# Extra identity products on TensorE around the long waits of an eight-stage kernel

## The diff under test

A new helper, `keep_busy`, multiplies the identity by itself `n` times into the first 128 columns of one PSUM bank. Nothing waits for these products by name and nothing reads them. Calls of it are put into PE's programs, each at a fixed place with a fixed count.

```diff
+def keep_busy(nc, T, bank, n):
+
+    for _ in range(n):
+        nc.tensor.matmul(T.PS[:, bank, 0:P], T.ident[:, :], T.ident[:, :], start=True, stop=True)
...
 # l0_attention, ahead of the turn of the group-normed rows
             pe.wait_ge(w_ready, 4)
+            keep_busy(nc, T, 7, 40)
...
 # l0_ffn, at its start, and after each of the eight projection steps
         def _(pe):
+            keep_busy(nc, T, 7, 14)
             pe.wait_ge(mask_in, 16)
...
                     if f == L0_FC - 1 and b % 2:
                         t.then_inc(proj_mm, 1)
+                keep_busy(nc, T, 7, 3 if f < L0_FC - 1 else 10)
...
 # l1_attention, at its start, after each of the first probe steps, and at its end
         def _(pe):
+            keep_busy(nc, T, 0, 24)
             for p in range(4):
...
             for m in range(probed(-1)):
                 probes(m)
+                keep_busy(nc, T, 6, 2)
...
             denominator(B * GROUPS - 1)
+            keep_busy(nc, T, 2, 18)
...
 # l1_ffn, at its start, and ahead of the turn of the routed products
         def _(pe):
+            keep_busy(nc, T, 7, 24)
             turn_xn(nc, pe, T, xn_ready, xn_turned)
...
             t.then_inc(low_mm, 1)
+            keep_busy(nc, T, 3, 22)
             for b in range(B):
                 pe.wait_ge(t_ready, b + 1)
...
 # the expert layers (l2_ffn and l3_ffn), at their start and at their end
         def _(pe):
+            keep_busy(nc, T, 7, 22)
             turn_xn(nc, pe, T, xn_ready, xn_turned)
...
             shared_pieces(before, pieces)
+            keep_busy(nc, T, 0, 12)
...
 # l3_attention, at its start, and around the last projection
         def _(pe):
+            keep_busy(nc, T, 0, 10)
             pe.wait_ge(wk_in, 16)
...
             project(B - 2)
+            keep_busy(nc, T, 0, 12)
             project(B - 1)
+            keep_busy(nc, T, 0, 18)
```

## The program it belongs to

```python
x = x + _L0_xattn_ref(_layernorm(x, axis=-1), ctx_2048, ctx_2048, ...)   # retention with a group norm
x = x + _L0_ffn_ref(_layernorm(x, axis=-1), w_fc, w_proj)                # fp8 grid, squared relu
x = x + _L1_xattn_ref(_layernorm(x, axis=-1), ctx_2048, mask, mask, ...) # 16 heads of 8, softmax
x = x + _L1_ffn_ref(_layernorm(x, axis=-1), weight, gate_w, A_w, B_w)    # 8 low-rank experts, top 2
x = x + _L2_xattn_ref(_layernorm(x, axis=-1), ctx_2048, Wq, Wk, Wv)      # 32 heads of 8
x = x + _L2_ffn_ref(_layernorm(x, axis=-1), w_router, wg, wu, wd, sg, su, sd)  # 8 experts, top 2, and 2 shared
x = x + _L3_xattn_ref(_layernorm(x, axis=-1), ctx_2048, mask2, ...)      # 16 heads of 16
x = x + _L3_ffn_ref(_layernorm(x, axis=-1), gate_w, w_gate, w_up, w_down, ...) # 8 experts, top 2, and a shared one
```

## The kernel as it stood

| what | value |
|---|---|
| time, median of 3 runs (range) | 996.14 us (990.35 to 1014.35) |
| the profiled execution's own time | 993.63 us |
| its span | 991.8 us |
| mean granted TensorE clock | 0.890 |
| busy: PE / DVE / ACT / POOL | 817.3 / 478.4 / 302.4 / 195.2 us |
| MATMUL records | 5638 |

### Profiler output for the unedited kernel

One profiled execution on the slowest core, in us unless ns is written; L12 is line 12 of the kernel. 1 busy time (PEld: TensorE's weight loads), 2 busy tenths in 40 slices (PEclk: granted clock), 3 DMA queues, 4 the chain that ended last, 5 costly groups with the idle time before them and its releaser, 6 DMA issues. The chain is left out here.

```text
span 991.8 us, 14726 instructions
## 1 busy us (share of the span) xinstructions
PE 817.3 (82%) x5638; PEld 555.8 (56%) x5638; DVE 478.4 (48%) x1024; ACT 302.4 (30%) x479; POOL 195.2 (20%) x191
## 2 busy tenths in 40 slices
PE   5746738998998488995999999999996883788992
PEld 4533313444443376664887666666783562776771
DVE  3795883667783449244421222222227499432324
ACT  3414713334555126551111212121113331113320
POOL 0000000347888101000330000000142001060014
PEclk9978857579999689997999999999997897698997
DMA  8103315324220100006970111111022000722323
GB/s 267 70 8 96 93 37 131 92 51 98 53 51 1 54 1 1 3 3 217 391 290 6 32 38 38 38 33 37 27 75 65 1 3 2 226 85 85 108 74 106
DMA packets 61526, 76.51 MB, mean 77 GB/s; under 512 B 8611, under 2 KB 54931, under 8 KB 60179
## 3 DMA queue, kind: packets, MB, share of 16 engines
q1 hardware_dynamic: 56355, 65.41, 21.3%
q0 software_dynamic: 3072, 8.39, 2.6%
q10 hardware_dynamic: 2032, 1.77, 0.5%
HBM read 54.58 MB, written 20.58 MB: 76 GB/s over the span
## 5 line engine op out<-in xcount | busy, mean ns | idle before, releaser
L1637 PE MATMUL PS<-arena,XN 128*128 x368 | 135.4, 511 | 1.1 <-ACT XN L1709 1.1
L1589 PE MATMUL PS<-XNT,arena 128*128 128x256 f32 x448 | 104.3, 392 | 0.9 <-ACT CTX L1715 0.9
L918 DVE TENSOR_REDUCE arena<-PS 128x2 f32<-128x512 f32 x128 | 82.0, 685 | 40.6 <-PE PS L800 39.4
L1637 PEld LDWEIGHTS PS<-arena,XN 128*128 128x128 f32 x368 | 67.2, 193 | 52.1 <-issue 46.2
L1589 PEld LDWEIGHTS PS<-XNT,arena 128*128 128x128 f32 x448 | 87.9, 197 | 14.0 <-ACT CTX L1715 1.7
L1847 DVE TENSOR_TENSOR CTX<-CTX,PS 128x640 f32<-128x640 f32 (+1 forms) x46 | 26.7, 580 | 131.3 <-ACT CTX L1723 131.3
L1566 POOL DMA_INDIRECT arena<-slot_results,arena x32 | 30.7, 960 | 287.9 <-DMA slot_results<-CTX 278.7
L897 ACT ACTIVATE arena<-PS 128x1024 f32<-128x1024 f32 x64 | 65.2, 1023 | 67.8 <-PE PS L822 65.4
L759 POOL TENSOR_TENSOR arena<-arena 128x1024 f32<-128x1024 f32 x32 | 75.1, 2352 | 35.3 <-PE PS L847 32.4
L1656 PE MATMUL PS<-arena,XN 128*128 x322 | 77.4, 380 | 1.6 <-DVE XN L1851 1.6
L1811 DVE TENSOR_TENSOR arena<-CTX,PS 128x256 f32<-128x256 f32 x56 | 23.5, 421 | 100.0 <-ACT CTX L1703 99.9
(11 more groups left out here) (285 smaller groups left out, 1257.4 us busy)
## 6 DMA issues: line engine op xcount, KB each, us to landing
arena<-in_l2f_gate_up SPq DMA_DIRECT2D x10, 1280.0 KB, 15.9
arena<-in_l2f_down SPq DMA_DIRECT2D x10, 640.0 KB, 15.1
CTX<-slot_rows SPq DMA_DIRECT2D x46, 128.0 KB, 2.0
scr_k<-arena SPq DMA_DIRECT2D x24, 192.0 KB, 2.5
arena<-scr_k SPq DMA_DIRECT2D x8, 576.0 KB
arena<-scr_q SPq DMA_DIRECT2D x24, 192.0 KB
arena<-in_l3f_gate_up SPq DMA_DIRECT2D x10, 352.0 KB, 4.6
slot_results<-CTX SPq DMA_DIRECT2D x24, 128.0 KB, 1.7
```

What stands on the lines that cost most here:

```text
L918: nc.vector.tensor_reduce(MX[:, b, PC * k:PC * k + PC], PS[:, (RING * (2 * b + k // HH) + k % HH) % 2, :].rearrange("p (c s) -> p c s", c=PC),
L1589: t = nc.tensor.matmul(PS[:, n % 4, half * QUARTER:(half + 1) * QUARTER], WSGU[p // 4][:, c, half * cols + starts[k]:half * cols + starts[ ...
L1637: i = nc.tensor.matmul(GU[:, lo:hi], ROWST[:, t % 2, c, :], WGU[:, bass.ds(expert[t], 1), c, lo:hi], start=(c == 0), stop=(c == DC - 1))
```

## Measured

Change in run time: -1.6%.

The changed kernel takes 978.41 us (median of 4 runs, 975.04 to 980.79), against 994.55 us before (4 runs). The ratio is 0.9837, with a 95% interval of 0.9801 to 0.9873: 1.6% faster. The profiled execution took 975.04 us, the fastest of the four, with a span of 973.2 us; it is 18.6 us shorter than the span of the profile before. A ratio leaves disturbed executions out, so it need not be the quotient of the medians.

What follows compares the result with a forecast made beforehand. The prediction took PE at half clock to bound the kernel at the changed places. Terms of -14, -12, -7 and +4 us made -29 us from about 994, so 965 us, range 945 to 985.

Steps and rivals of the forecast that it cites:

- faster by over 2%: Whole kernel: the outcome given a chance of 0.70, against 0.26 for within 2% and 0.04 for slower by over 2%.
- the loop of the l1 attention: First probes of the l1 attention: if the clock no longer falls, 171 records of 30 us need 16, -14 us.
- The three norms: Three norm stages: some 12 us at half clock each become 6 to 8 where the clock is held, -12 in all.
- The first sublayers, the l1 projections and the l3 attention: These stages together: an estimated -7 us.
- the strongest way to the other side: Added products end well before each wait does, the clock falls anyway, late ones delay real work: about 1000 us.
- The cost of the added products: Added products that run past their wait, and those between probes: an estimated +4 us.

## Looking back

### Why the prediction was right in its direction and range, and where it erred

The forecast was 965 us, a gain of 29 us, in a range of 945 to 985. Measured were 978.41 us, a gain of 16 us, or 1.6% (ratio 0.9837, 0.9801 to 0.9873). The direction and the range held; faster by over 2% was called the likeliest, and it came out within 2%. The range, 40 us wide, held although its largest term failed by 10 us and more, so that it held says little for that term.

**The main cause of the outcome.** The gain is TensorE work that ran at the half clock level (1.2 GHz) and now runs at the full one (2.4 GHz), in the stages that got the added products, above all behind the layer norms; it stops at 16 us because the loop of the l1 attention, which was to bring 14, kept falling back to half clock. The mean granted clock rose from 0.890 to 0.954. The five stages behind the l1 attention took 666.69 us before and 654.72 after, 12.0 us less, and 9.7 to 12.2 us less in all six profiles of kernels that have the calls of these stages; the l2 attention, the one stage among them without a call, took 88.68 us before and 88.69 after. When only the calls that act on the l1 attention were kept, the l2 and l3 expert layers and the l3 attention went back to their times of before (302.67, 150.33 and 85.69 us), and the whole was 0.9988 of before (0.9946 to 1.003). The level shows in the l1 feed-forward: its routing product took 6.05 us before, in a stretch that was mostly at 0.50, and 3.94 after, with the clock at 1.00.

**The step that failed: the loop of the l1 attention, minus 14 us if the clock no longer fell in the first probes.** It didn't fall there any more, but later. From its first probe to the end of its block the loop took 158.8 us before, 154.9 after in one profile and 161.5 in another: a gain of 3.9 us, and a loss of 2.7. TensorE, being faster, reached batches 2 and 3 before their key and query stacks had landed. It waited 2.33 and 1.32 us, or 2.5 us in the other profile, and the clock then stood at half for some 3 and 10 us, or for over 20. Once more in each profile it fell behind a wait for VectorE's maxima, of 1.16 and of 0.80 us, and stood at half for some 3 and 11 us. That the fall and not the wait was the price was shown by filling these waits with 10 and 8 more identity products: the clock then stood at 1.00 through the whole block, the loop took 148.5 and 149.0 us in two profiles, and the kernel took 973.42 us where the changed kernel on the same chip took 983.8 (medians; one of its six executions took 972.67). Filled so, the loop gains 10 us, and the falls behind the waits for VectorE are gone as well, though a wait of 0.80 us is still there; what decides whether so short a wait costs the clock stays open. The 14 us were thus a fair measure of what the clock is worth there, somewhat high; the mistake was to let the gain come with the clock held at the start of the loop alone.

The trace of the kernel before held a hint: its only wait for such a stack, 0.95 us, came once the clock had risen. A loop at full clock from its start meets the stacks of batches 2 and 3 sooner than they land.

**The three norms, 4 us each, 12 in all.** They brought 9.3: the l1 feed-forward 5.2 us, the l3 expert layer 3.5 and the l2 expert layer 0.6. The size per norm was right in the first two, though one stage by itself is a rough measure: with the same code the l3 expert layer took 144.87 to 148.99 us in six profiles. The term took the 12 us at half clock of the l3 expert layer for all three; in the l2 expert layer the router took only 4.55 us before the change, in place of 7.00, at a mean clock of 0.80. In the l2 expert layer TensorE entered at half clock, so that its 22 products took 7.75 us and delayed the turn of the normed rows by 1.8 us; the turn, faster by 2.5, won that back, and then the clock fell in the router. In the l3 expert layer it fell in the router too, but the router itself was 2.4 us faster.

**The first sublayers, the l1 projections and the l3 attention, an estimated 7 us.** The l1 projections ended 2.95 us sooner after the norm's first statistics (19.53 in place of 22.48), in every profile in which the norm's products stood. The l3 attention gained 2.7 us, and 0.6 to 2.6 in the other profiles. The rest of the first attention gained nothing in the profile of the changed kernel (24.95 us before and after); in the five other profiles with its 40 products it took 26.45 to 26.86 us, a loss of 1.5 to 1.9, and 24.95 again where they were left out. Here what was called the strongest way to the other side came true in part: the products end 1.74 us before the work behind them, and the clock falls all the same.

**The cost of the added products, an estimated 4 us.** One product of 128 columns takes two records of about 0.12 us each when they follow each other at full clock (44 records in 5.15 us, in the l3 norm), 0.23 us where 0.22 was estimated. Most did hide in a wait. The overrun of 1.8 us in the l2 expert layer is the largest that the profile shows.

The Trainium skill, "TensorE: Matmul & The Clock Gate", "HAM oscillation — how this bites in real kernels", describes a loop whose waits for DMA let the clock fall again each time round. This trace agrees in that each of the waits of 2.33 and 1.32 us for a DMA was followed by half clock; they are shorter than the waits described there, and with the waits filled one of 0.99 us was not followed by it. Part 1 of the same page of the Trainium skill says that the number of products at the start of a kernel that run at the low level varies from run to run. No run here shows that; what differs here between two profiles of one kernel is where the clock falls inside a loop, with 154.9 and 161.5 us for it.

### What to carry to other kernels

Filler products are worth what the work behind them gains by the clock, so they must last until that work starts: look at the clock with which the stage is entered, as a count that fits the wait at one level overruns it at the other (22 products took 5.15 us in one stage and 7.75 in another). An engine made faster reaches its next wait sooner, so ask for every input of a sped-up loop whether it will still be there in time. Fill a short wait inside a loop too, if what follows it is bound by TensorE: 18 products in two waits were worth 10 us here, by the medians.

### What the runs showed of the hardware that was not expected

The clock can fall right behind a long stretch of full activity. In the first attention 40 products ran for 9.09 us at full clock; 1.74 us of idle time later the clock fell during the 16 transposes behind them. The windows of that stretch, and one line for these transposes and one for others of the same shape (min/median/max ns):

```profile
50.00:54.00 4.00, 4.00 (x39) 4.00 (x38) 3.96 (x11) 0.98 (x1) 1.51 (x1) 1.00 0.02 4
...
56.00:57.00 1.00, 0.34 (x2) 0.15 (x2) 0.96 (x4) 0.00 (x0) 0.00 (x0) 1.00 0.00 0
57.00:60.00 3.00, 2.99 (x11) 1.99 (x12) 3.00 (x7) 1.09 (x2) 0.00 (x0) 0.61 0.00 0
```

```profile
L1054 PE MATMUL PS<-ident,XN x48: 272/273/332, 324.3 to 835.5; 128*128 128x128 f32 x48
...
L332 PE MATMUL PS<-ident,arena x16: 328/417/476, 56.7 to 60.8; 128*128 128x128 f32 x16
```

The clock stood at 1.00 through the products and the idle time, and at 0.61 from 57 to 60 us. The median of L332 is 417 ns against 273: products ahead of the wait did not protect the work behind it. In the routers of the two expert layers, too, the clock fell, 2 to 3 us behind a wait of 0.8 us, while PE had 32 narrow records (8 or 9 columns) in flight; in other profiles of the same code these routers ran through at full clock, in 3.77 and 3.74 us, and it fell right behind them. Which of the two, the wait or the narrow records, has to do with it is not shown. A high busy share of PE doesn't tell the level either: before the change PE was busy for 9.64 to 10.00 of every 10 us and stayed at 0.50 for 30 us.
